# The projection as seven block products per pair of samples instead of eight, with the kernel's low parts made by GpSimd

### What is the reference?

```python
def _L0_cond_ref(x, c, weight, c_weight, bias):          # grouped convolution, 9 taps, 4 groups
    out = lax.conv_general_dilated(x, weight, ..., feature_group_count=GROUPS)
    return out + jnp.einsum('nd,od->no', c, c_weight)[:, :, None] + bias[None, :, None]

def _L0_ffn_ref(x, gate, kernel, bias, lora_A, lora_B, lora_A_shared, lora_B_shared):
    base_out = jnp.matmul(x, kernel) + bias              # (32*128 x 2048) @ (2048 x 2048)
    ...                                                  # + two low-rank terms, one gated per 4 samples
    return base_out + delta

x = x + _L0_ffn_ref(_L0_cond_ref(x, ...), ...)           # y
x = x + _L1_ffn_ref(_L1_cond_ref(x, ...), ...)           # z = agg_w[n] @ y + agg_b[n], then attention
```

### Which lines change?

Samples are taken in 16 pairs and the kernel in 2 x 2 blocks of 1024 rows by 512 columns (two column halves, one after the other). For a pair (1, 2) with inner halves, A11, A12 (sample 1) and A21, A22 (sample 2), seven products replace eight: `front` makes S1 to S4 of the samples (VectorE) and T1 to T4 of the first column half's blocks (GpSimd) and stores them in DRAM; `project` makes T1 to T4 of the second column half (GpSimd, 16 pieces between its other work). `project` then has 8 groups of four pairs, 7 products each, 4 pairs per product: 224 steps of 24 matmuls. One kernel tile (2 MB) serves four steps, and there are two places for it; each step reads its own 512 KB A tile, with five places. ScalarE makes the high parts, VectorE the low parts of A, GpSimd the low parts of the kernel tiles. A product that belongs to several outputs stays in its PSUM bank and is accumulated on. Stores of z and yz go out from GpSimd's queue instead of ScalarE's. The loops in `project` are unrolled. The weights of `attend` are loaded at the end of `project`; their low parts are made by GpSimd.

```diff
+            def pair_sums(p):                                   # front, VectorE
+                ...
+                dve.tensor_tensor(sums[:, S3 - S2, :, :], ct[0][:, lo, :], ct[1][:, lo, :], ALU.subtract).then_inc(s_ok, 1)
+                dve.tensor_tensor(sums[:, S1 - S2, :, :], ct[1][:, lo, :], ct[1][:, hi, :], ALU.add).then_inc(s_ok, 1)
+                dve.wait_ge(s_ok, 4 * p + 1)
+                dve.tensor_tensor(sums[:, 0, :, :], ct[1][:, hi, :], sums[:, S3 - S2, :, :], ALU.subtract).then_inc(s_ok, 1)
+                dve.wait_ge(s_ok, 4 * p + 3)
+                dve.tensor_tensor(sums[:, S4 - S2, :, :], ct[0][:, hi, :], sums[:, 0, :, :], ALU.subtract).then_inc(s_ok, 1)
...
+        def kernel_tile(f):                                     # project
+            cp, ph = f // (PHASES * NGRP // 2), f % PHASES
+            if ph in (0, 4, 6):
+                return kernel_block(a, cp, int(ph > 0), int(ph == 6))
+            o = {1: T2, 2: T3, 3: T4, 5: T1}[ph]
+            return scr["kt"][cp, o].rearrange("p (k d) -> p k d", k=KH)
...
+            for s in range(NSTEP):                              # SyncE
+                ...
+                    sp.wait_ge(quarter, 4 * s)
+                    load_a(s + 4)
+                ...
+                if i == GP - 1 and s // GP + 2 < NSTEP // GP:
+                    f = s // GP + 2
+                    ...
+                    for t in range(4):
+                        sp.wait_ge(quarter, 4 * s + t + 1)
+                        sp.wait_ge(k_hi, 4 * (f - 2) + t + 1)
+                        load_k(f, t)
...
+            def kernel_low(f, t):                               # GpSimd
+                k = slice(2 * t, 2 * t + 2)
+                pool.wait_ge(k_hi, 4 * (f - 1) + t + 1)
+                pool.tensor_tensor(k_lo_t[f % 2][:, k, :], k_raw[f % 2][:, k, :], k_hi_t[f % 2][:, k, :].bitcast(F32),
+                                  ALU.subtract).then_inc(k_lo, 1)
...
+            for s in range(NSTEP + 4):                          # GpSimd
+                ...
+                    if i == 0 and f:
+                        kernel_low(f, 3)
+                    if i and f + 1 < NSTEP // GP:
+                        kernel_low(f + 1, i - 1)
+                ...
+                if s >= 8 and s % 5 == 3 and (s - 8) // 5 < 16:
+                    sums_load((s - 8) // 5)
+                for m in fin_at(s - 2):
+                    store(m)
+                for m in fin_at(s + 2):
+                    if m >= 2:
+                        load_ag(m)
+                if s >= 10 and s % 5 == 0 and (s - 10) // 5 < 16:
+                    sums((s - 10) // 5)
+                ...
+            for t in range(4, 8):
+                weights_low(t)
...
-            def turn(half, b, u):                               # TensorE
-                ...
-                    for kc in range(QK * j, QK * (j + 1)):
-                        for lhs, parts in ((chi, (khi, klo)), (clo, (khi,))):
-                            for h in range(2):
-                                for rhs in parts:
-                                    mm = pe.matmul(out[h][:, :], lhs[:, kc, :],
-                                                   rhs[:, kc, h * BANK:(h + 1) * BANK], ...
+            def product(s):
+                g, ph, i = step_of(s)
+                f = s // GP
+                out = spare[i % 2] if ph == 4 else chain[i]
+                ...
+                if s >= 2:
+                    pe.wait_ge(a_lo, s - 1)
+                for t in range(4):
+                    if i == 0 and f:
+                        pe.wait_ge(k_lo, 4 * (f - 1) + t + 1)
+                    for kc in range(2 * t, 2 * t + 2):
+                        for lhs, rhs in ((a_hi_t, k_hi_t), (a_hi_t, k_lo_t), (a_lo_t, k_hi_t)):
+                            mm = pe.matmul(out[:, :], lhs[s % NSLOT][:, kc, :], rhs[f % 2][:, kc, :], ...
+                    mm.then_inc(quarter, 1)
```

More of the change, by code:

```diff
@@ L26 @@
 BANK = 512
+NP, GP = N // 2, 4
+PHASES = 7
+A11, A12, A22, S2, S3, S1, S4 = range(7)
+T2, T3, T4, T1 = range(4)
 F32 = mybir.dt.float32
@@ L149, in front @@
         la_st = [at.sem(f"la_st{i}") for i in range(2)]
-        la_in = [at.sem(f"la_in{i}") for i in range(2)]
+        la_in = at.sem("la_in")
         lb_in = [at.sem(f"lb_in{i}") for i in range(NJ // 2)]
@@ L466, in _ @@
                                        ACT.Copy).then_inc(fb_ok, 1)
+                if n >= N - 4:
+                    first_kernel(n - (N - 4))
+            act.wait_ge(first_in, 32)
+            for i in range(2):
+                act.activation(a_hi[i][:, :, :], a_raw[i][:, :, :], ACT.Copy).then_inc(first_hi, 1)
             ax_copy(N // 2 - 1)
@@ L592, in project @@
         agl = at.sb("agl", [P, C], F32R)
-        zb = [at.sb(f"zb{i}", [P, 1]) for i in range(2)]
+        zb = at.sb("zb", [P, N])
         st = at.sb("st", [P, 2, 6])
[L595 to L598, removed]
+        axr = at.sb("axr", [P, 4, C])
+        axt = at.sb("axt", [P, 4, C])
+        axp = at.sb("axp", [P, 8, C], F32R)
@@ L600, in project @@
+        bhi = at.sb("bhi", [P, 2, HALF], F32R)
         blo_at = -(-nc.sbuf_base // 32) * 32
-        blo = at.sb("blo", [P, HALF], F32R)
-        braw = nc.alloc_sbuf_tensor_at("proj_braw", [P, HALF], F32, offset=blo_at)
+        blo = at.sb("blo", [P, 2, HALF], F32R)
+        braw = over("braw", [P, 2, HALF], F32, blo_at)
         bias = at.sb("bias", [P, HALF])
-        k_in = [at.sem(f"k_in{t}") for t in range(KC // 2)]
-        k_hi, k_lo = at.sem("k_hi"), at.sem("k_lo")
-        w_in = [at.sem(f"w_in{t}") for t in range(KC // 2)]
@@ L617, in project @@
[L617 to L628, removed]
-        block = ctx.enter_context(nc.Block())
@@ L631, in turn_of @@
[L631 to L640, removed]
-        def before(half, b, u):
-            if u:
-                return half, b, u - 1
-            if isinstance(b, int) and b == 0:
-                return half - 1, B - 1, SPB - 1
-            return half, b - 1, SPB - 1
@@ L649, in weights_after @@
-        def weights_after(t):
-            return (2 * (t + 1) * (UH + BOT) - 1) // (QK * HALF)
-        def bodies(eng, body):
-            for half in range(2):
-                body(half, 0)
-                with eng.Fori(1, B - 1) as b:
-                    body(half, b)
-                body(half, B - 1)
+        tq = z0[:, :].rearrange("p (t d) -> p t d", d=BANK // 2)
+        chain, spare, z_ps = ps[0:4], ps[4:6], ps[6:8]
+        a_in = [at.sem(f"a_in{i}") for i in range(NSLOT)]
+        k_in = [at.sem(f"k_in{t}") for t in range(4)]
@@ new lines, in project @@
+        x_in, ag_in, b_in, ax_in, zb_in, bias_in = (
+            at.sem(s) for s in ("x_in", "ag_in", "b_in", "ax_in", "zb_in", "bias_in"))
+        t_in, t_ok, t_st = at.sem("t_in"), at.sem("t_ok"), at.sem("t_st")
+        w_in = [at.sem(f"w_in{i}") for i in range(2)]
+        w_hi, w_lo, z0_in = at.sem("w_hi"), at.sem("w_lo"), at.sem("z0_in")
+        quarter = at.sem("quarter")
+        a_hi, a_lo, k_hi, k_lo = (at.sem(s) for s in ("a_hi", "a_lo", "k_hi", "k_lo"))
+        added, biased = at.sem("added"), at.sem("biased")
@@ new lines, in y_of, with fin_slot, fin_at, sample_of @@
+        def y_of(g, i, b):
+            return yb[:, i, :] if b else ya[g % 2][:, i, :]
+        def fin_slot(m):
+            g, k = divmod(m, 8)
+            return STEPS_G * g + (FIN if g < NGRP - 1 else FIN_LAST)[k]
+        def fin_at(slot):
+            for m in range(max(0, 8 * (slot // STEPS_G - 1)), min(NFIN, 8 * (slot // STEPS_G + 1))):
+                if fin_slot(m) == slot:
+                    yield m
+        def sample_of(m):
+            g, k = divmod(m, 8)
+            return g, k % 4, k < 4, 2 * (GP * (g % (NGRP // 2)) + k % 4) + (k < 4), g // (NGRP // 2)
@@ L690, in _ @@
+            sp.wait_ge(quarter, 4 * (NSTEP - GP))
+            sp.wait_ge(yz_st, 16 * 8 * (NGRP - 1))
+            for t in range(5):
+                load_w(t)
+            sp.wait_ge(t_st, 64 * 16)
+            sp.dma_start(z0[:, :], scr["z"][0]).then_inc(z0_in, 16)
+            sp.wait_ge(quarter, 4 * NSTEP)
+            for t in range(5, 8):
+                load_w(t)
             sp.wait_ge(z0_in, 16)
-            for i in range(2):
-                sp.wait_ge(yz_st[i], 16 + 16 * N)
-            sp.wait_ge(z_st, 16 + 16 * 2 * N)
+            sp.wait_ge(z_st, 16 * NFIN)
@@ L858, in yz_store, with load_b @@
-        def yz_store(act, half, b, u):
-            t, t2 = turn_of(half, b, u)
-            act.wait_ge(yz_out, 2 + t + 1)
-            act.dma_start(scr["yz"][SPB * b + u, :, half * HALF:(half + 1) * HALF], yo[u % 2][:, :])\
-               .then_inc(yz_st[u % 2], 16)
-        def edges(half, b, u):
-            first = half == 0 and isinstance(b, int) and b == 0 and u == 0
-            last = half == 1 and isinstance(b, int) and b == B - 1 and u == SPB - 1
-            seam = half == 0 and isinstance(b, int) and b == B - 1 and u == SPB - 1
```

(182 more changed lines are left out.)

647 lines of the change are left out of this document (348 added, 299 removed).

### What did one profiled run look like?

The page is one execution under the profiler, slowest core; times in us unless marked ns, Lnnn a source line. Parts: engine busy times, 40 slices in busy tenths (PEclk is TensorE's granted clock), DMA queues, the critical chain, the costliest instruction groups (busy, mean ns, idle before and its releaser), DMA issues. The chain is left out here.

```text
span 2775.1 us, 38640 instructions
## 1 busy us (share of the span) xinstructions
PE 2659.3 (96%) x14223; PEld 2288.2 (82%) x14223; DVE 1381.0 (50%) x2507; ACT 813.7 (29%) x1358; POOL 145.2 (5%) x268
## 2 busy tenths in 40 slices
PE   6789997999999999998999999999997999999998
PEld 6779997778777877877777877877786999999997
DVE  4445664543343444345443343343345767666766
ACT  3223443322122222123222122222223444444443
POOL 1010000000000000001000000000001000000000
PEclk8889998999999999999999999999999999999999
DMA  6785885233333333335333233233336344443433
GB/s 238 229 279 198 291 292 171 84 130 105 124 120 122 122 112 118 110 129 217 124 130 113 104 124 129 96 129 115 124 124 213 138 148 170 145 172 141 176 139 133
DMA packets 139926, 421.65 MB, mean 152 GB/s; under 512 B 27449, under 2 KB 57105, under 8 KB 113073
## 3 DMA queue, kind: packets, MB, share of 16 engines
q1 hardware_dynamic: 97088, 239.37, 25.6%
q10 hardware_dynamic: 23040, 100.67, 8.8%
q0 software_dynamic: 19728, 80.65, 8.8%
HBM read 271.29 MB, written 147.23 MB: 151 GB/s over the span
## 5 line engine op out<-in xcount | busy, mean ns | idle before, releaser
L970 PE MATMUL bank<-khi,proj_chi 128*128 128x512 f32 x2048 | 813.6, 397 | 24.3 <-DVE klo L759 17.7
L970 PE MATMUL bank<-klo,proj_chi 128*128 128x512 f32 x2048 | 807.7, 394 | 0.0
L970 PE MATMUL bank<-khi,proj_clo 128*128 128x512 f32 x2048 | 647.5, 397 | 0.0
L970 PEld LDWEIGHTS bank<-khi,proj_chi 128*128 128x128 f32 x2048 | 386.4, 189 | 115.7 <-issue 24.9
L768 ACT ACTIVATE proj_chi<-raw 128x512 fp32r<-128x512 f32 x256 | 160.1, 631 | 1049.6 <-PE bank L970 678.7
L970 PEld LDWEIGHTS bank<-klo,proj_chi 128*128 128x128 f32 x2048 | 386.3, 189 | 95.3
L970 PEld LDWEIGHTS bank<-khi,proj_clo 128*128 128x128 f32 x2048 | 385.9, 188 | 94.9
L787 DVE TENSOR_TENSOR proj_clo<-raw,proj_chi 128x512 fp32r<-128x512 f32 x256 | 176.0, 687 | 278.9 <-ACT proj_chi L768 276.9
L1133 PE MATMUL bank<-wh,zh 128*128 128x288 f32 x1024 | 227.3, 303 | 0.6 <-DVE zl L1318 0.6
L1133 PE MATMUL bank<-wh,zl 128*128 128x288 f32 x1024 | 219.8, 296 | 0.0
L1133 PE MATMUL bank<-wl,zh 128*128 128x288 f32 x1024 | 219.4, 296 | 0.0
(11 more groups left out here) (209 smaller groups left out, 3538.6 us busy)
## 6 DMA issues: line engine op xcount, KB each, us to landing
raw<-scr_ct SPq DMA_DIRECT2D x64, 1024.0 KB, 5.1
fr_xb<-in_xph SPq DMA_DIRECT2D x32, 1024.0 KB, 7.0
scr_ct<-fr_ct SPq DMA_DIRECT2D x32, 1024.0 KB, 8.7
proj_yo<-in_x SPq DMA_DIRECT2D x64, 512.0 KB, 3.5
scr_z<-proj_zo ACTq DMA_DIRECT2D x64, 512.0 KB, 2.7
scr_yz<-proj_yo ACTq DMA_DIRECT2D x64, 512.0 KB, 2.6
raw<-scr_z SPq DMA_DIRECT2D x32, 1024.0 KB, 4.8
att_yz<-scr_yz POOLq DMA_DIRECT2D x32, 1024.0 KB, 5.1
```

The costliest lines, as they stand in the source:

```text
L970: mm = pe.matmul(out[h][:, :], lhs[:, kc, :], rhs[:, kc, h * BANK:(h + 1) * BANK], start=(kc == 0 and lhs is chi and rhs is khi), stop=(kc ...
```

### How long did it take before?

| what | before |
|---|---|
| median of 3 runs | 2775.83 us (2775.67 to 2779.31) |
| profiled execution: its time / its span | 2776.75 us / 2775.1 us |
| TensorE matmul busy | 2659.3 us (96%), 14223 instructions |
| TensorE weight load busy | 2288.2 us (82%) |
| VectorE busy | 1381.0 us (50%) |
| ScalarE busy | 813.7 us (29%) |
| GpSimd busy | 145.2 us (5%) |
| mean granted TensorE clock | 0.976 |
| bytes moved by DMA | 421.65 MB, 152 GB/s over the span |

### What did the forecast say?

The prediction took TensorE to bound the projection: 180 us fewer matmuls plus 18 us less waiting, minus 20 us for a longer front and tail, about 175 us saved, giving 2605 us, range 2570 to 2690.

### What happened to the run time?

Slower: a run takes 2.2% more time than it did.

The changed kernel took 2838.24 us (median of 4 runs, 2831.15 to 2849.37), beside 2776.14 us for the kernel before: a ratio of 1.0225, 95% interval 1.0188 to 1.0262. It is slower by 2.2%, where faster by 6% was forecast. The profiled execution has a span of 2832.6 us beside 2775.1 us, 57.5 us more.

What follows compares the result with a forecast made beforehand.

Steps and rivals of the forecast that it cites:

- 6016 matmuls take 1410 us: Projection: seven products need 6016 matmuls instead of 6784, at 0.2344 us each 1410 instead of 1590 us, 180 us less.
- at most 2.5 us: Projection: GpSimd makes one quarter kernel tile's low part per step of about 6.3 us, taking at most 2.5 us, plus stores.
- The rival named in the prediction: Projection: GpSimd's subtractions slow or queue, over 7.8 us per quarter tile, 224 steps giving about 2850 us; slower had chance 0.12.
- the transfers fit: Projection: reading 235 MB in place of 80, about 245 GB/s, should fit, since the front carried 304 GB/s.
- the term of 8 us: Front: it ends some 8 us later, since the last four sums must be made and stored.
- the 18 us of waiting: Before the projection: most of TensorE's 17.7 us wait for klo goes, as the first kernel tile is split earlier.
- VectorE's idle third: Front, 300 to 400 us: the samples' sums, 64 VectorE operations like the 1.22 us ones, should fit VectorE's idle time.
- The tail: End of projection: some 12 us longer, since GpSimd makes the weights' last low parts after the last stores.

### Why was the prediction wrong?

The main cause of the slower time is that GpSimd's subtractions stop VectorE. While GpSimd subtracts two SBUF tiles (220 times, 2.4 us each), a VectorE operation whose two inputs are both in SBUF does not get on: the subtractions that make the low parts of the A tiles, 1.2 us each where no GpSimd subtraction ran beside them, took 2.3 us in the mean of all 222, and up to 9.5 us where GpSimd had several pieces in a row. VectorE's low part of y then comes late, and TensorE waited 105 us for it, where it had waited 19 us. With the low parts of the kernel tiles put on VectorE and nothing else changed, the kernel took 2727.16 us in place of 2838.24 us, which is 1.7% less than the kernel before.

The forecast was 178 us less than before; the profiled execution was 57.5 us longer. Of these 236 us, the edits show 111 us to be GpSimd stopping VectorE, 30 us the order of a store and a load in the front, and some 15 us GpSimd's work behind the last products. With the three undone together the seven products gave 2680.99 us, 98 us less than the kernel before (ratio 0.9655) and 76 us more than the 2605 us predicted. Some 42 of these lie ahead of the first product; what causes the 76 us stays open.

Point by point:

- That TensorE limits the projection and that 6016 matmuls take 1410 us was right. With the low parts on VectorE, the stretch of the products is 1458.5 us, of which TensorE waits 46.3 us (for the low part of y, for kernel tiles, for z): 1412 us remain. In the changed kernel it waits 129 us of 1569; the last 28 us go mostly with the clock that is granted after a wait (in the 4 us behind one wait of 9 us it was 0.50, the lower level of 1.2 GHz). By the clock records of the two traces, 200 of the matmuls in this stretch run at that level, one every 0.427 us in place of 0.231, and 97 with the low parts on VectorE: that is 20 of the 28 us.
- The step that failed is how GpSimd was weighed against the length of a step: "at most 2.5 us" per quarter tile against 6.3 us. The size was right (median 2.42 us); GpSimd itself was waited for only 21.7 us. But each engine was counted alone, with the durations it had when the other was idle, and GpSimd's subtractions were priced at nothing for VectorE. VectorE was taken to have room, and it did: with 220 operations more it was busy 1035 of 1458 us. What it had no room for was being stopped in the middle of its order.
- The rival named in the prediction, GpSimd slowed beside VectorE to over 7.8 us a tile, gave the right side with the two engines exchanged: GpSimd's mean was 2.56 us. That its 2850 us lie near the measured 2838 is luck, and the sum does not come out either: 224 steps of 7.8 us are 1747 us, 337 more than the 1410 of the forecast, which makes some 2940 us.
- That the transfers fit was right for the projection: they ran at 244 GB/s from 1400 to 1800 us with the low parts on VectorE, and TensorE was busy 389 of 400 us.
- In the front the term of 8 us was mis-sized; it measured 73 us (TensorE's last matmul of the front starts at 544.7 us, before at 471.4). Of the 18 us of waiting ahead of the first product that were to go, some 10 went (from 17.7 to 7.2 us), so that the first product came 62 us later. The 2 MB stores of the pair sums stood ahead of the loads of x in SyncE's queue: SyncE waited 92.5 us (from 80 to 480 us) for the sums before it could issue them, and x landed after 12.0 us in the median instead of 7.0 us. With only that order exchanged it waited 21.0 us, x landed after 8.9 us, and the first product came 30 us earlier. Leaving out GpSimd's block sums, with the store still ahead of the load, gained nothing. What remains, 33 us to the first product, is not settled. The added transfers are one suspect (with all three undone 347 GB/s from 300 to 485 us, 254 GB/s before). VectorE is another: the sums "should fit into VectorE's idle third" from 300 to 400 us, and in the changed kernel they did (81.5 of 100 us busy), but with the load of x first it was 91.8 of 100.
- The tail was put at 12 us and measured 38 us. Three z (where one was left before) go through matmul, copy and store after the last product, and GpSimd's weight subtractions take 10.3 us behind the last store. With those on VectorE the tail fell by 15 us, from 54.5 to 39.4 us (17 us before).

### What carries over to other kernels?

Before work moves to GpSimd, look at what VectorE does at the same time: if both have two SBUF inputs, VectorE's time is not its sum of durations, and what stands behind in its order comes late by whole GpSimd instructions. A share of 50% on one engine is no proof of room on both together. A load that stands in an engine's queue behind a store waits until what is stored has been made, and then lands later too: issue the load first.

### What did the runs show of the hardware?

- A VectorE operation that GpSimd held ran, by its end, almost whole after GpSimd's instruction: 95 of the 96 subtractions of A tiles that took over 1.3 us ended 1.08 to 1.09 us after the end of a GpSimd subtraction, and they take 1.21 us alone. A gap between two GpSimd subtractions of 0.5 us, in which GpSimd issued a DMA, was not enough (997.85 to 998.35 us): an addition of the bias on VectorE lasted 6.58 us over both. The longest VectorE operation of its kind took 9.47 us.
- The order of recorded starts protected VectorE only in part. Of 21 subtractions of A tiles that are recorded as starting 0.37 to 1.04 us ahead of a GpSimd subtraction, 15 took their usual 1.21 to 1.23 us, and the GpSimd subtractions beside them up to 3.11 us (VectorE at 1672.74 us, GpSimd at 1673.11 us). The other 6 were held, the longest one among them (VectorE at 1021.25 us, GpSimd at 1021.93 us). The Trainium skill ("SBUF — State Buffer", section "🔬 SBUF: two separate sides") says that whichever starts first gets the shared ports for its whole instruction. The 15 agree with that and the 6, by their recorded starts, do not.
- The recorded start of a GpSimd subtraction does not show when the hold begins. Another 6 subtractions of A tiles are recorded 1.47 to 1.76 us ahead of it, longer than they take, and were held all the same (2.8 to 5.1 us). GpSimd was issuing DMAs up to its subtraction then; but 16 that ran beside DMA issues alone took at most 1.22 us. What decided is not shown.
- The two engines did not lose alike. GpSimd's 220 subtractions had a median of 2.42 us, and the longest was 3.50 us, about one VectorE operation more; VectorE could be held through three GpSimd operations in a row.
